# Layer 0's value bias folded into the output bias on the chip; four later masks made by GpSimd

**Profile.** One profiled execution on the slowest core, in us unless ns is written; L12 is line 12 of the kernel. 1 busy time (PEld: TensorE's weight loads), 2 busy tenths in 40 slices (PEclk: granted clock), 3 DMA queues, 4 the chain that ended last, 5 costly groups with the idle time before them and its releaser, 6 DMA issues. The chain is left out here.

```text
span 154.8 us, 4193 instructions; the slowest of 8 cores (153.3 to 154.8 us)
## 1 busy us (share of the span) xinstructions
PE 145.1 (94%) x1690; PEld 84.9 (55%) x1690; DVE 131.7 (85%) x252; ACT 120.0 (78%) x204; POOL 38.2 (25%) x43
## 2 busy tenths in 40 slices
PE   6999999999998897999879999999999999999990
PEld 2644222232353444777444557766766668767980
DVE  0176699999999999877868998989899989999764
ACT  3258799999988999944629998888888985888922
POOL 5140004577390895630200000000011000141100
PEclk9999999999999999999999999999999999999998
DMA  4939965559993000000000000000000000002002
GB/s 146 154 46 134 157 108 137 206 57 130 139 169 61 0 4 0 4 4 0 0 0 2 0 4 0 0 6 0 4 0 4 0 0 4 2 4 70 4 0 68
DMA packets 5747, 7.08 MB, mean 46 GB/s; under 512 B 224, under 2 KB 4320, under 8 KB 5728
## 3 DMA queue, kind: packets, MB, share of 16 engines
q0 software_dynamic: 3168, 4.19, 20.4%
q1 hardware_dynamic: 2560, 2.63, 5.3%
HBM read 10.49 MB, written 0.52 MB: 71 GB/s over the span
## 5 line engine op out<-in xcount | busy, mean ns | idle before, releaser
L698 DVE CUSTOM_DVE_ANT_0 stage<-bank,bias_mask 128x1024 f32<-128x1024 f32 x32 | 37.9, 1221 | 5.2 <-issue 4.1
L876 ACT ACTIVATE stage<-stage,row_max 128x1024 f32<-128x1024 f32 x32 | 36.3, 1140 | 2.7 <-DVE row_max L698 2.7
L855 ACT ACTIVATE ring<-stage 128x1024 f32<-128x1024 f32 x32 | 32.4, 1046 | 2.4 <-DVE stage L611 1.9
L401 PEld LDWEIGHTS bank<-ident,stage 128*128 128x128 f32 x256 | 27.5, 140 | 11.7 <-ACT stage L876 9.7
L401 PE MATMUL bank<-ident,stage 128*128 128x128 f32 x256 | 32.9, 278 | 0.5 <-DVE y L635 0.2
L886 ACT ACTIVATE ring<-bank 128x512 f32<-128x512 f32 x32 | 19.1, 597 | 8.6 <-PE bank L401 8.6
L611 DVE SCALAR_TENSOR_TENSOR stage<-bank,clip_mask 128x1024 f32<-128x1024 f32 x16 | 18.8, 1218 | 2.9 <-issue 1.6
L708 DVE COPY ring<-bank 128x512 f32<-128x512 f32 x32 | 20.6, 684 | 0.2 <-PE bank L401 0.2
L986 POOL TENSOR_TENSOR ctx_t<-ctx_t,scaled 128x512 f32<-128x512 f32 x10 | 12.8, 1281 | 26.3 <-DVE scaled L628 26.3
L382 PE MATMUL bank<-k1x_t,q1x_t 32*128 32x512 f32 x64 | 18.0, 639 | 1.3 <-ACT k1y_t L834 0.8
L299 PE MATMUL bank<-q_t,k_t 32*128 32x128 f32 (+2 forms) x256 | 18.4, 401 | 0.7 <-DVE stage L611 0.3
(11 more groups left out here) (91 smaller groups left out, 161.2 us busy)
## 6 DMA issues: line engine op xcount, KB each, us to landing
bias_mask<-adj POOLq DMA_DIRECT2D x1, 2048.0 KB, 18.1
clip_mask<-adj_t POOLq DMA_DIRECT2D x1, 1024.0 KB, 13.5
c_in<-pack_c SPq DMA_DIRECT2D x1, 768.0 KB, 7.4
clip_mask<-adj_t POOLq DMA_DIRECT2D x1, 512.0 KB, 8.2
x_tok<-x SPq DMA_DIRECT2D x1, 512.0 KB, 6.0
a_in<-pack_a SPq DMA_DIRECT2D x1, 387.0 KB, 3.1
b_in<-pack_b SPq DMA_DIRECT2D x1, 384.0 KB, 6.5
clip_mask<-adj_t POOLq DMA_DIRECT2D x2, 128.0 KB, 6.6
```

Source lines behind the costliest of these rows:

```text
L401: mm = pe.transpose(bank_of(name)[:, t * P:(t + 1) * P], stage[:, u % STAGE, (HT * c + t) * P:(HT * c + t + 1) * P], ident[:, :])
L698: dve.tensor_tensor_reduce(out=stage[:, u % STAGE, :], in0=bank[:, 2 * (u % 2):2 * (u % 2) + 2, :].rearrange("p h n -> p (h n)"), in1=bias ...
L855: act.activation(ring[:, u % RING0, :], stage[:, u % STAGE, :], ACT.Exp, scale=EXP_SCALE0).then_inc(l0_exped, 1)
L876: act.activation(stage[:, u % STAGE, :], stage[:, u % STAGE, :], ACT.Exp, bias=row_max[:, u:u + 1], scale=-1.0, accum_out=row_sum[:, u:u + ...
```

**Old kernel.**

| what | before |
|---|---|
| time, median of 3 | 156.35 us |
| the profiled execution's own time / its span | 156.62 us / 154.8 us |
| spans of the 8 cores | 153.3 to 154.8 us |
| PE, DVE, ACT, POOL busy | 94%, 85%, 78%, 25% |
| DVE clip L611 (1024 columns) | x16 and x16, mean 1218 and 1210 ns |
| POOL L986 (512 columns, f32) | x10, 1281 ns |
| busy between 20 and 28 us: PE, DVE, ACT | 8.00, 7.94, 7.91 us |
| busy between 28 and 44 us: PE, DVE, ACT, POOL | 15.50, 16.00, 15.81, 10.01 us |
| busy between 44 and 60 us: PE, DVE, ACT, POOL | 14.66, 15.93, 14.29, 10.58 us |

**Computes.**

```python
# layer 0
q, k, v = (split_heads(x @ W.T + b) for W, b in ((Wq, bq), (Wk, bk), (Wv, bv)))
kc, vc = k.reshape(B, H, Nc, 128, Dh), v.reshape(B, H, Nc, 128, Dh)
scores = clip(einsum('bhnd,bhjcd->bhnjc', q, kc) / sqrt(Dh), -10, 10)
scores = where(mask == 0, -10.0, scores)
attn = softmax(scores, axis=-1)                    # over c, the 128 keys of one chunk
ctx = einsum('bhnjc,bhjcd->bhnd', attn, vc)
out = layernorm(ctx @ Wo.T + bo + x) * gamma + beta
x = layernorm(x + out)
# layer 1: attention over all 1024 keys, where(adj == 0, -inf, scores)
x = layernorm(x + attention1(x))
```

**Modification.** Bias and masks.

The value bias is no longer added to the values. One matmul multiplies it by the output weights, ScalarE copies the result times 8 into `bo_row`, and GpSimd adds the output bias to that row before it is used. The output weights travel in `pack_b` in place of the spread value bias. TensorE's wait for the constants moves from ahead of the first value projection to ahead of the first sums, its wait for `c_in` from pair 8 to layer 1's first projection. The late masks of pairs 8 to 11 are made by GpSimd between its adds, those of pairs 12 to 15 still by VectorE.

```diff
+POOL_MASKS = 12
...
-BIASES = ("Q0", "K0", "Q1x", "K1x", "Q1y", "K1y")
+BIASES = ("Q0", "K0", "V0", "Q1x", "K1x", "Q1y", "K1y")
...
-C_WEIGHTS = ("O0", "Q1x", "K1x", "Q1y", "K1y", "V1", "O1")
+C_WEIGHTS = ("Q1x", "K1x", "Q1y", "K1y", "V1", "O1")
...
-    + [("V0.0", 6, "act"), ("K0.1", 7, "act"), ("V0.1", 6, "act"), ("Q0.1", 7, "act")]
+    + [("BO", 5, "act"), ("V0.0", 6, "act"), ("K0.1", 7, "act"), ("V0.1", 6, "act"), ("Q0.1", 7, "act")]
...
-        ones = sb("ones", [P, P])
+        ones = sb("ones", [P, HD])
+        bo_row = sb("bo_row", [P, P])
...
-               "V0": b_in[:, B_W:B_W + P]}
+               "V0": b_in[:, B_W:B_W + P], "O0": b_in[:, B_W + P:B_W + 2 * P]}
         w_t.update({w: c_in[:, i * P:(i + 1) * P] for i, w in enumerate(C_WEIGHTS)})
-        v0_row = b_in[:, B_W + P:B_W + 2 * P]
...
-                    if w == "V0":
-
-                        pe.matmul(bank_of(name), ones[0:1, :], v0_row[0:1, None, :].to_broadcast([1, HT, P]),
-                                  start=True, stop=False, skip_group_check=True)
                     for t in range(last - first):
                         mm = pe.matmul(bank_of(name)[:, t * P:(t + 1) * P], x_all[:, t * P:(t + 1) * P], w_t[w],
-                                       start=w != "V0", stop=True, skip_group_check=w == "V0")
+                                       start=True, stop=True)
                 else:
                     mm = pe.matmul(bank_of(name)[:, 0:(last - first) * P], w_t[w], x_all, start=True, stop=True)
                 mm.then_inc(filled, 1)
...
+            def project_value_bias():
+
+                pe.matmul(bank_of("BO")[:, 0:P], b_col["V0"].to_broadcast([P, P]), w_t["O0"], start=True, stop=True)\
+                  .then_inc(filled, 1)
...
             score0(0)
-            pe.wait_ge(consts_made, 4)
             pe.wait_ge(b_loaded, DMA)
+            project_value_bias()
             project("V0.0")
-            pe.wait_ge(taken["act"], taken_by("K0.r"))
+            pe.wait_ge(taken["act"], taken_by("BO"))
             score0_when_free(1)
             project("K0.1")
             pe.wait_ge(taken["act"], taken_by("V0.0"))
...
             score0_when_free(2)
             pe.wait_ge(taken["act"], taken_by("K0.1"))
             project("Q0.1")
+            pe.wait_ge(consts_made, 4)
...
-                    pe.wait_ge(c_loaded, DMA)
...
+            pe.wait_ge(c_loaded, DMA)
             project("K1x.0")
...
-                    dve.wait_ge(clip_made, (1, 2, 3, 3, 4, 4, 5, 5)[kt] if block == 0 else u // 2 - 2)
+                    if T <= u // 2 < POOL_MASKS:
+                        dve.wait_ge(late_made, u // 2 - T + 1)
+                    else:
+                        dve.wait_ge(clip_made, (1, 2, 3, 3, 4, 4, 5, 5)[kt] if block == 0 else u // 2 - POOL_MASKS + 6)
...
-                if T <= p + 4 < PAIRS:
+                if POOL_MASKS <= p + 4 < PAIRS:
                     make_late_mask(p + 4)
...
+            def take_value_bias():
+                act.wait_ge(filled, filled_by("BO"))
+                act.activation(bo_row[:, :], bank_of("BO")[:, 0:P], ACT.Copy, scale=float(T)).then_inc(taken["act"], 1)
...
             take_keys("K0.r", k0_t[:, P:HALF])
+            take_value_bias()
             exp0(0)
...
-                pool.tensor_tensor(target[:, tiles, :], x_tok[:, tiles, :], spread(row_of(row)), ALU.add)\
+                row = bo_row[:, :] if layer == 0 and target is x_bo else row_of(row)
+                pool.tensor_tensor(target[:, tiles, :], x_tok[:, tiles, :], spread(row), ALU.add)\
                     .then_inc(inputs_biased, 1)
+            def add_output_bias():
+                pool.wait_ge(taken["act"], taken_by("BO"))
+                pool.tensor_tensor(bo_row[:, :], bo_row[:, :], row_of(BO0), ALU.add).then_inc(bo_made, 1)
+                pool.wait_ge(bo_made, 1)
+            def make_late_mask(p):
+                block, kt, count = pair_of(p)
+                first, last = BLOCKS[block]
+                pool.wait_ge(adj_t_loaded[4], DMA)
+                pool.tensor_scalar(late_mask[:, p - T, :].rearrange("p (k n) -> p k n", k=count),
+                                   clip_mask[:, kt:kt + count, first * P:last * P], 0.0, 0.5, ALU.is_equal, ALU.subtract)\
+                    .then_inc(late_made, 1)
...
             pool.wait_ge(consts_made, 3)
-            for p in range(1, 4):
-                add_pair(p)
+            add_pair(1)
+            make_late_mask(8)
+            add_pair(2)
+            make_late_mask(9)
+            add_pair(3)
             pool.dma_start(bias_mask[:, :, :], adj_view).then_inc(adj_loaded, DMA)
+            make_late_mask(10)
+            add_pair(4)
             pool.wait_ge(x_loaded, DMA)
             pool.wait_ge(c_loaded, DMA)
-            add_pair(4)
+            add_output_bias()
             bias_input(0, 0, x_bo, BO0)
             add_pair(5)
+            make_late_mask(11)
             bias_input(0, 1, x_bo, BO0)
             add_pair(6)
             add_pair(7)
...
-        pack_b = np.concatenate([x_b.T[:, HALF:], np.asarray(L0_gnn_Wv).T, rows(L0_gnn_bv)], axis=1)
+        pack_b = np.concatenate([x_b.T[:, HALF:], np.asarray(L0_gnn_Wv).T, np.asarray(L0_gnn_Wo).T], axis=1)
```

More of the change, by code:

```diff
@@ L240, in build @@
         q_bias_scaled = sem("q_bias_scaled")
-        clip_made, bias_made = sem("clip_made"), sem("bias_made")
+        clip_made, late_made, bias_made = sem("clip_made"), sem("late_made"), sem("bias_made")
+        bo_made = sem("bo_made")
         filled = sem("filled")
@@ L322, in sums @@
                 for h in range(HEADS):
-                    mm = pe.matmul(bank[HD * h:HD * (h + 1), SUMS, :], ones[:, 0:HD],
+                    mm = pe.matmul(bank[HD * h:HD * (h + 1), SUMS, :], ones[:, :],
                                    ring[:, (2 * p + h // 2) % RING0, (h % 2) * HALF:(h % 2 + 1) * HALF], start=True, stop=True)
@@ L1082, in turned @@
         return np.roll(np.asarray(w), -2 * HD, axis=0)
-    biases = (L0_gnn_bq, L0_gnn_bk, L1_gnn_bq, L1_gnn_bk, turned(L1_gnn_bq), turned(L1_gnn_bk))
+    biases = (L0_gnn_bq, L0_gnn_bk, L0_gnn_bv, L1_gnn_bq, L1_gnn_bk, turned(L1_gnn_bq), turned(L1_gnn_bk))
     cols = [np.asarray(b).reshape(P, 1) for b in biases]
-    weights = (L0_gnn_Wo, L1_gnn_wq, L1_gnn_wk, turned(L1_gnn_wq), turned(L1_gnn_wk), L1_gnn_wv, L1_gnn_wo)
+    weights = (L1_gnn_wq, L1_gnn_wk, turned(L1_gnn_wq), turned(L1_gnn_wk), L1_gnn_wv, L1_gnn_wo)
     pack_c = np.ascontiguousarray(np.concatenate(
```

**After the run.** Faster: a run takes 1.5% less time than it did.

| what | before | after |
|---|---|---|
| time, median of 4 | 156.32 us (156.16 to 156.55) | 153.92 us (153.75 to 154.52) |
| ratio, 95% interval | 1 | 0.9851 [0.9836, 0.9866] |
| the profiled execution's own time / its span | 156.62 / 154.8 us | 153.75 / 152.0 us |
| POOL busy over the span | 25% | 30% |

What follows compares the result with a forecast made beforehand. ScalarE was taken to bound layer 0 up to pair 8 and VectorE after it. The start's 1.6 us and the masks' 1.1 us gave 2.7 us, cut to 2.4 us for new waits: 153.9 us, range 153.0 to 155.3 us.

Steps and rivals of the forecast that it cites:

- The start: Layer 0's start: without the two bias matmuls, ScalarE's four waits for TensorE, together 1.6 us, all come back.
- the bias copy on ScalarE: Layer 0's start: ScalarE's extra copy falls into its idle time before exponential 0 and costs nothing.
- The pace: Layer 0: ScalarE sets the pace up to pair 8, about 3.04 us a pair; after pair 8 VectorE sets it.
- The masks: VectorE up to pair 8: its 1.1 us lag behind ScalarE's inverse, built up by masks, goes; about 1.1 us is kept.
- about 1.1 us a mask: GpSimd, 28 to 44 us: four masks at about 1.1 us each fit its about 6 us idle, ready before their clips.
- The strongest way to the other side: GpSimd takes 4 us or more a mask, VectorE waits and loses: about 158 us; slower by over 0.2% has chance 0.05.
- The allowance of 0.3 us for new waits: Whole kernel: a little off the 2.7 us sum for new waits, among them the clip masks' transfer, leaving 2.4 us.

**Why the prediction was right in the total, and where a step of it missed.**

S below is the stretch from ScalarE's first exponential to layer 1's first row maximum, which the cores repeat within 0.1 us (one core of the run before is 0.4 us shorter): 69.39 us before, 66.88 us after. The late masks are the mask tiles of pairs 8 to 15, of which the change moves those of pairs 8 to 11 from VectorE to GpSimd. "The fold alone" is the change with all these masks back on VectorE, and "the masks alone" is the kernel before with the four masks on GpSimd.

**The outcome and its main cause.** The kernel went from 156.32 to 153.92 us. 153.9 us was forecast, with 153.0 to 155.3 us as range. The main cause is that the two one-row matmuls of the value bias, about 1.1 us each, left the chain of first scores and projections: with only these two taken out of the kernel before, S fell by 1.60 us, of 2.51 us for the whole change. The other 0.91 us is the net of masks and waits between VectorE and GpSimd. All of the 2.51 us but 0.01 is there when VectorE scales pair 8: counted from the first exponential, that scaling starts 2.50 us earlier (34.79 and 32.29 us).

**The start: 1.6 us, right.** The forecast added up ScalarE's four waits for TensorE before the first sums, 0.20, 0.51, 0.58 and 0.33 us. ScalarE's first exponential to its first Ln took 7.98 us before and 6.39 us after, 1.59 us less. Its make-up was slightly other than the sum. The fourth wait, for the first sums, stayed at 0.34 us, so the waits that went were 1.29 us. The other 0.3 us came from ScalarE's instructions overlapping: one that follows directly on another starts about 0.1 us before its end, and this overlap was lost at each of the three waits. The steps from an exponential to the instruction behind it fell from 1.25, 1.55 and 1.64 us to 0.94, 0.95 and 0.98 us. That the bias copy on ScalarE costs nothing was right: it ran in idle time, 0.67 us ahead of the exponential.

**The pace: right but for its last step.** The forecast had ScalarE set layer 0's pace up to pair 8. It sets the pace at 3.04 us a pair after the change, and VectorE's scalings start 0.09 us behind its inverse instead of 0.6 to 0.9 us in pairs 5 to 7. Before the change the step from pair 7's inverse to pair 8's was 3.20 us (40.13 to 43.33 us), so ScalarE was held up there too; after, it is 3.04 us.

**The masks: 1.1 us forecast, 0.91 us measured, by a mechanism that the step missed.** The step said that a mask costs VectorE 0.26 to 0.83 us, that the four masks had built up the 1.08 us by which VectorE lagged behind the inverse at pair 8, and that this lag goes. 0.34 us of it stayed: pair 12's mask met GpSimd's add of pair 7 and took 0.50 us, where a free mask of 0.28 us leaves 0.12 us; so the lag gave 0.74 us, and ScalarE's shorter step to pair 8 the other 0.17 us. More than the size, the cause was missed: a mask by itself takes 0.26 to 0.29 us. What is above that is the wait for a GpSimd instruction under way. Three rows show it: a mask of 0.73 us ended 0.16 us behind GpSimd's add (35.36 and 35.20 us, before), one of 1.12 us ended 0.15 us behind it (33.98 and 33.83 us, with the fold alone), one of 1.20 us ended 0.14 us behind it (with the masks alone). The same holds on all cores read for S, in the kernels before and after and in all the experiments: each of the 220 masks above 0.30 us began during a `tensor_tensor` of GpSimd and ended 0.12 to 0.16 us behind it, and none of the other 148, of 0.26 to 0.29 us, began during one. The forecast had the spread of 0.26 to 0.83 us in hand and did not ask what made it.

The parts do not simply add up, as the forecast took them to. The masks moved alone took 0.24 us off S (156.32 against 156.56 us): VectorE came to pair 12's mask 0.84 us earlier, but the GpSimd add that the mask met, before as well, ended only 0.19 us earlier. Moved on top of the fold they took 1.29 us off. Of this, 0.38 us is what the fold alone had lost of its 1.60 us: its own short add to the bias row, 0.45 us on GpSimd, put the next add later across a mask, which took 1.12 us instead of 0.73. With only the two matmuls left out, and so without that short add, the mask stayed at 0.73 us and nothing was lost. With the masks moved alone and two adds of GpSimd held back by one wait, S fell by another 0.89 us (155.42 us). And with the fold, all masks left on VectorE and GpSimd's adds kept off most of them, the kernel took 154.17 us, ratio 0.9854 [0.9836, 0.9872], against 0.9851 [0.9836, 0.9866] for the change. There S was 67.06 us. So all but 0.2 us of what moving the masks gave on top of the fold can be had with their work left on VectorE: it is the meetings of masks and GpSimd's instructions that cost the time.

The Trainium skill's page SBUF — State Buffer, section Who interferes with whom, states that VectorE and GpSimd share a pair of ports as an exclusive lock, that a `tensor_scalar` in a two-port mode takes it, and that the later one of the two blocks fully until the earlier is done; a VectorE instruction outside these modes with at most one input in SBUF does not contend. The ends 0.14 to 0.16 us behind GpSimd's agree with it. So do the clips, which read scores from PSUM and kept their 1.21 us beside a busy GpSimd. That the masks run in a two-port mode is not shown by any run here; the experiments show the wait, and the lock as its reason is argued.

**GpSimd: about 1.1 us a mask forecast, 1.93 us measured.** The estimate from its f32 adds of 1.28 us was too low by 0.8 us. The conclusion held with little to spare: GpSimd was busy 15.75 of the 16 us from 28 to 44 us, and TensorE waited 0.34 us for its add of pair 7. With the four masks made by no engine S was 66.95 us on the four cores with a granted clock of 0.998 and more, against 66.88 us, so the slow masks cost nothing. The strongest way to the other side was a GpSimd that takes 4 us or more for a mask; it took half of that, and VectorE lost nothing by it.

**The allowance of 0.3 us for new waits,** among them the clip masks' transfer, was not called for: behind the first clip VectorE's rows show no wait on a transfer. It makes up for the 0.17 us that the mask step had too much, and that the total came out within 0.1 us of the forecast is in part this luck.

**What to carry to other kernels.**

When the instances of one short bf16 instruction on VectorE have very different times, lay GpSimd's timeline beside them before costing them: here every time well above the least one was a wait for a GpSimd instruction, and waits and another order in GpSimd's program bought nearly as much as moving the work (154.17 and 153.92 us). A short instruction added to GpSimd can cost VectorE time too, by where it puts the next one. Parts of a change that shift either engine in time are then not additive, so each is measured alone and with the others. At a start where one engine fills projections between another's first steps, the idle time before each step of the waiting engine gives about the size of what can be had: here it was 1.62 us and 1.59 us came back, although one of the four waits stayed and lost overlap made up for it.

**What was not expected of the hardware.**

- A `tensor_scalar` with two operations on 128x512 bf16 took GpSimd 1.93 us and VectorE 0.26 us, 7 times less; GpSimd's f32 `tensor_tensor` of the same 512 columns took 1.28 us, so on GpSimd the smaller type and the single tensor input went with a longer time, not a shorter one.
- VectorE's short bf16 instruction met a running GpSimd add and grew to as much as 1.20 us, 0.26 to 0.29 us free. The profile shows this wait as busy time of VectorE, not as idle time. VectorE's f32 clips and scalings showed no such growth: in the kernel before they took 1.21 to 1.23 us and 0.66 to 0.69 us, from least to most.
